# Decoder layer on eight cores: a new order of TensorE's work in self attention, and one maximum product behind every tile of cross attention

## The chip, the cores and the metric

The kernel runs on the 8 cores of one Trainium2 chip. Each core handles 4 of the 32 sequences by itself; nothing is exchanged between cores. The metric is the device time in microseconds of the slowest core.

## The reference

One decoder layer, normalized after each of its three parts. The core of what is computed:

```python
x = _layernorm(x + self_attention(x))          # 32 x 56 tokens of 128, 16 heads of 8, 4 key groups, causal
x = _layernorm(x + cross_attention(x, ctx))    # ctx: 32 x 1500 x 96; 8 heads of 64
x = _layernorm(x + mixture_of_experts(x))      # 8 experts, 2 per token, and a shared one
# each attention:
p = softmax(q @ k.T * scale)
out = (p @ v).reshape(b, t, c) @ W_out + bias
```

Everything is float32. The kernel folds the products of weights (`Wq` with `Wk`, `Wv` with `Wo`) once per call, and splits operands of the large products into a high and a low part, so that three fast products stand for one exact one.

## The kernel before, in words

The order of work on all engines is one list, `SCHEDULE`, made by `schedule()`. Each engine walks this list and issues those entries that it has a stage for, strictly in that order; semaphores tie the engines together. SyncE does the same with the loads. An entry such as `("S1", 0, 2)` is stage S1 of pair 0 (two sequences are a pair of 112 rows), part 2.

Self attention of a pair: `S0k`, `S0q` (keys and queries from `xt`, L480/L481 and L470), `S1` (four products whose row maxima VectorE takes, L488/L490 and L897), `S2` (the maxima transposed by TensorE, L499, and added to the queries, L903), `S3` (four scores, L507/L509, exponentials by ScalarE, L752), `S4` (value products, L517), `O` (transposes), `S5`, `S6` (output projection), `stats1` and `x1` (the first normalization: statistics on VectorE L920/L922, the reciprocal root on GpSimd L1091 and L1093, applied by VectorE L926 to `x_ln`), `S7` (its transpose, L547), `S8` (cross attention's queries, L556, split by ScalarE into `xq_hi`, by VectorE into `xq_lo`). The banks of PSUM go round in two lanes; `take` makes TensorE wait until a bank and its data are free, `freed` until an engine is through with a stage.

Beside it run the folded weights: `prod_qk` (L601, reads `p_whole`, where the load `x_wqk` landed) and `prod_vo` (L612), copied out by ScalarE as `qk_out` and `vo_out`, and the splits of loads: `ct` (context, 3 chunks per sequence), `v` (3 parts) and `w` (nine pieces of expert weights), each a copy by ScalarE (`ct_hi`, `v_hi`, `gu_hi`, L734) and a subtraction by GpSimd (`ct_lo` L1111, `v_lo` L1117, `gu_lo` L1123). `fill` issues products of zeros (L718) that nobody reads.

Cross attention of sequence n has 12 tiles t. For each, `scores` is three products (L643 to L645), `exp` is two exponentials per pair of tiles (L831 `p_hi`, L833 `p_whole`), `lo` their difference on VectorE (L954 `p_lo`), `sums` three products with the values (L658 to L660), four tiles behind. The row maxima of the next sequence come from 12 coarser products `max` (L622), each reduced by VectorE (L946 `mx`); two banks alternate, so product k waits until reduction k-2 is done. After the twelfth, `negm` (L949) and `mrow` (L566) put the maxima into the next sequence's queries. `paces` says how many `max` stand behind each tile. Pair 1's self attention is threaded between the tiles of sequence 0 by `lane`, and the maxima of sequence 0 stand in a stretch of their own ahead of its tiles.

Of the kernel before, what the change touches and what calls it, by code (L numbers as in the profile page):

```python
# [185 lines left out]
def bass_decoder_layer(nc, x_t, x_n, ctx_n, ctx_t, s_w, s_wp_t, s_bias, x_wqk, x_wvo, gate_w, w_all, consts, out):  # L186
    with ExitStack() as ctx:
# [263 lines left out]
        def _(pe):  # L451
# [621 lines left out]
        def _(pool):  # L1073
# [136 lines left out]
```

## Time and profile before

| | |
|---|---|
| time, median of 3 | 154.29 us (154.28 to 154.34) |
| the profiled execution | 154.33 us, span 152.5 us on the slowest core |
| cores 0 to 5 | 150.9 to 151.4 us |
| cores 6 and 7 | 152.5 us |
| busy: TensorE, VectorE, ScalarE, GpSimd | 90%, 70%, 60%, 45% of the span |

The span is the first to the last instruction of a core; the time of the whole execution is 1.83 us more. Everything below is from this one execution. Engines are written PE (TensorE), DVE (VectorE), ACT (ScalarE), POOL (GpSimd).

### The profile page before, as it was taken

The numbers are of one execution on the slowest core, as the hardware profiler recorded it, in microseconds if no ns is written. First come the engines' busy times: TensorE is split into PE (matmuls) and PEld (weight loads), VectorE is DVE, ScalarE is ACT, GpSimd is POOL, SyncE is SP. The second block draws the span as 40 slices with busy tenths as digits, with TensorE's granted clock in tenths as the row PEclk, the third lists the DMA queues.
The fourth block names the chain that finished last, engine by engine and source line by source line (L and its number), as shares of the span: only waits on it lengthen the run. The fifth ranks groups of instructions, "written<-read, shape, count | busy, mean of one in ns | idle before, by whom it ended". The sixth has DMA issues, their size and how long they took to land.

```text
span 152.5 us, 2216 instructions; the slowest of 8 cores (150.9 to 152.5 us)
## 1 busy us (share of the span) xinstructions
PE 136.9 (90%) x735; PEld 105.3 (69%) x735; DVE 106.3 (70%) x222; ACT 91.3 (60%) x164; POOL 68.8 (45%) x74
## 2 busy tenths in 40 slices
PE   6998987998979979988989999998999979999960
PEld 2875555745758858866868688896887858768850
DVE  0267371888498782899878987497467696798552
ACT  4465624555596768794968858858569423443420
POOL 8915353278499846645548494344530001301001
PEclk9999996899999999999999999999999999999997
DMA  6899951033842513204330002100000000000000
GB/s 134 167 221 150 194 165 65 4 102 98 225 138 59 151 53 101 53 0 120 136 106 0 0 0 85 71 0 0 0 0 0 4 0 2 2 0 3 17 0 15
DMA packets 4675, 10.07 MB, mean 66 GB/s; under 512 B 660, under 2 KB 2884, under 8 KB 4664
## 3 DMA queue, kind: packets, MB, share of 16 engines
q1 hardware_dynamic: 4520, 9.78, 25.5%
q10 hardware_dynamic: 144, 0.15, 0.4%
q8 instruction: 6, 0.10, 0.2%
q14 instruction: 5, 0.04, 0.1%
HBM read 9.81 MB, written 0.11 MB: 65 GB/s over the span
## 4 chain that ended last, share of the span: by engine, by line
PE 61%; DVE 26%; POOL 4%; issue 4%; ACT 2%; POOLq 0%; DVEq 0%
DVE mx L946 7%; PE ps_a L622 6%; DVE p_lo L954 6%; PE ps_u L658 5%; PE ps_u L659 5%; PE ps_u L660 5%; PE ps_b L643 4%; PE ps_b L644 4%; PE ps_b L645 4%; DVE r_ln L971 3%; PE ps_a L718 3%; PE ps_a L676 2%; PE ps_b L708 2%; PE ps_a L678 2%; PE ps_a L677 2%
## 5 line engine op out<-in xcount | busy, mean ns | idle before, releaser
L946 DVE TENSOR_REDUCE mx<-ps_a 112x1 f32<-112x500 f32 x48 | 31.1, 671 | 10.6 <-PE ps_a L622 10.3
L954 DVE TENSOR_TENSOR p_lo<-p_whole,p_hi 125x896 fp32r<-125x896 f32 x24 | 31.4, 1313 | 5.5 <-ACT p_whole L833 5.5
L831 ACT ACTIVATE p_hi<-ps_b 125x896 fp32r<-125x896 f32 x24 | 22.1, 920 | 17.6 <-PE ps_b L645 17.6
L833 ACT ACTIVATE p_whole<-ps_b 125x896 f32<-125x896 f32 x24 | 21.9, 914 | 0.0
L622 PE MATMUL ps_a<-ct_hi,xq_hi 96*112 96x500 f32 x48 | 19.8, 436 | 2.3 <-DVE mx L946 2.2
L1117 POOL TENSOR_TENSOR v_lo<-v_raw,v_hi 125x384 fp32r<-125x384 f32 x12 | 13.2, 1103 | 13.8 <-ACT v_hi L734 13.8
L658 PE MATMUL ps_u<-p_hi,v_hi 125*97 125x448 f32 x48 | 18.3, 381 | 0.7 <-DVE p_lo L954 0.7
L1111 POOL TENSOR_TENSOR ct_lo<-ct_raw,ct_hi 96x500 fp32r<-96x500 f32 x12 | 16.7, 1398 | 4.7 <-ACT ct_hi L734 4.7
L643 PE MATMUL ps_b<-xq_hi,ct_hi 97*125 97x448 f32 x48 | 18.0, 374 | 0.3 <-ACT p_whole L833 0.3
L644 PE MATMUL ps_b<-xq_lo,ct_hi 96*125 96x448 f32 x48 | 17.7, 368 | 0.0
L1091 POOL TENSOR_TENSOR rstd<-mv,eps 112x1 f32<-112x1 f32 x6 | 2.7, 458 | 33.0 <-DVE mv L922 33.0
L659 PE MATMUL ps_u<-p_lo,v_hi 125*97 125x448 f32 x48 | 17.6, 366 | 0.0
L660 PE MATMUL ps_u<-p_hi,v_lo 125*96 125x448 f32 x48 | 17.6, 366 | 0.0
L645 PE MATMUL ps_b<-xq_hi,ct_lo 96*125 96x448 f32 x48 | 17.5, 365 | 0.0
L1123 POOL TENSOR_TENSOR gu_lo<-w_raw,gu_hi 128x768 fp32r<-128x768 f32 x6 | 12.0, 1994 | 11.7 <-ACT gu_hi L734 11.7
L846 ACT ACTIVATE p_s<-ps_a 112x256 f32<-112x256 f32 x18 | 6.9, 385 | 12.9 <-PE ps_a L678 12.8
L622 PEld LDWEIGHTS ps_a<-ct_hi,xq_hi 96*112 96x112 f32 x48 | 8.5, 179 | 6.8 <-issue 5.7
L1123 POOL TENSOR_TENSOR wd_hl<-w_raw,wd_hl 128x768 fp32r<-128x768 f32 x3 | 7.9, 2636 | 7.6 <-ACT wd_hl L734 7.6
L643 PEld LDWEIGHTS ps_b<-xq_hi,ct_hi 97*125 97x125 f32 x48 | 8.9, 186 | 2.6 <-issue 0.7
L1037 DVE SCALAR_TENSOR_TENSOR ct_raw<-ps_a,wt,p_s 112x256 f32<-112x256 f32 x16 | 7.7, 482 | 4.2 <-ACT p_s L846 3.9
L644 PEld LDWEIGHTS ps_b<-xq_lo,ct_hi 96*125 96x125 f32 x48 | 9.0, 188 | 0.9
L645 PEld LDWEIGHTS ps_b<-xq_hi,ct_lo 96*125 96x125 f32 x48 | 9.0, 188 | 0.9
(224 smaller groups left out, 291.6 us busy)
## 6 DMA issues: line engine op xcount, KB each, us to landing
w_raw<-in_w_all SPq DMA_DIRECT2D x9, 384.0 KB, 3.4
ct_raw<-in_ctx_t SPq DMA_DIRECT2D x12, 187.5 KB, 6.0
v_raw<-in_ctx_n SPq DMA_DIRECT2D x4, 562.5 KB
p_whole<-in_x_wqk SPq DMA_DIRECT2D x1, 448.0 KB, 7.7
p_whole<-in_x_wvo SPq DMA_DIRECT2D x1, 448.0 KB, 11.5
cst<-in_consts SPq DMA_DIRECT2D x1, 180.0 KB, 3.1
sw<-in_s_w ACTq DMA_DIRECT2D x1, 145.5 KB, 2.9
xt<-in_x_t SPq DMA_DIRECT2D x1, 112.0 KB, 3.1
```

The lines of the kernel that those rows point to most:

```text
L622: mm(ps_a[k % 2][0:PT, 0:CHUNK], xq_hi[0:CX, n, r * PT:(r + 1) * PT], ct_hi[0:CX, s, chunk * CHUNK:(chunk + 1) * CHUNK], start=True, stop= ...
L643: mm(dst, ct_hi[:, s, keys], xq_hi[:, n, :], start=True, stop=False)
L644: mm(dst, ct_hi[0:CX, s, keys], xq_lo[:, n, :], start=False, stop=False)
L645: ins = mm(dst, ct_lo[:, s, keys], xq_hi[0:CX, n, :], start=False, stop=True)
L658: mm(ps_u[0:CX + 1, 0:XR], v_hi[0:KT, s, t, :], hi, start=(t == 0), stop=False, skip_group_check=True)
L659: mm(ps_u[0:CX + 1, 0:XR], v_hi[0:KT, s, t, :], lo, start=False, stop=False, skip_group_check=True)
L660: ins = mm(ps_u[0:CX, 0:XR], v_lo[0:KT, s, t, :], hi, start=False, stop=(t == NT - 1), skip_group_check=True)
L831: act_f(p_hi[use % 3][0:KT, :, :], src, ACT.Exp, scale=X_SCALE)
L833: act_f(p_raw[use % 2][0:KT, :, :], src, ACT.Exp, scale=X_SCALE).then_inc(exp_raw, 1)
L946: reduce(mx[:, r, chunk:chunk + 1], ps_a[k % 2][0:PT, 0:CHUNK], AX.X, ALU.max).then_inc(a_max, 1)
L954: tt(p_lo[use % 3][0:KT, :, :], p_raw[use % 2][0:KT, :, :], bits(p_hi[use % 3][0:KT, :, :]), ALU.subtract).then_inc(plo_set, 1)
L1123: ptt(lo, w_source(i), bits(hi), ALU.subtract).then_inc(w_pool, 1)
```

## The change

The entries of `SCHEDULE` are reordered; few operations are new. Six warm-up products instead of nine at the start, three new ones later. The three first transposes of pair 0's maxima become entries `T`, each after its own S1, into bank `ps_a[1]`. `prod_qk` leaves the S1 group. S4's products stand between S3's groups. `prod_vo` and `vo_out(0)` move behind S7 and S8. GpSimd's `residual` (L1099) is issued at `O` instead of ahead of everything. In cross attention, one `max` stands behind every tile from tile 1 of sequence 0 on, without a gap between sequences (9, 12, 12 products beside sequences 0, 1, 2 become 11, 12, 10); the second piece of weights after the prologue (`w` 2) moves from tile 0 to tile 1, `x1` of pair 1 from tile 4 to tile 3, `S8(1,1)` from sequence 1's tile 0 to sequence 0's tile 11.

```diff
-    add(("fill", 9, 0), ("S0k", 0), ("k_low", 0), ("masks", 0), ("S0q", 0), ("q_low", 0), ("masks", 1), ("S0k", 1),
-        ("S0q", 1), ("S1", 0, 0), ("S1", 0, 1), ("prod_qk", 0), ("S1", 0, 2), ("S1", 0, 3), ("ct", 0, 0), ("prod_qk", 1),
-        ("qk_out", 0), ("S2", 0), ("k_low", 1), ("q_low", 1), ("prod_qk", 2), ("ct", 0, 1))
-    groups("S3", 0, 0, 1, 2, 3)
-    add(("S1", 1, 0))
-    groups("S4", 0, 0, 1, 2, 3)
-    add(("prod_qk", 3), ("qk_out", 1), ("O", 0), ("ct", 0, 2), ("S1", 1, 1), ("S5", 0), ("S1", 1, 2), ("S6", 0),
-        ("stats1", 0), ("S1", 1, 3), ("prod_vo", 0), ("prod_vo", 1), ("vo_out", 0), ("x1", 0), ("S2", 1), ("S7", 0),
-        ("v", 0, 0), ("S8", 0, 0), ("S3", 1, 0), ("max", 0, 0), ("max", 0, 1), ("S8", 0, 1), ("w", 0))
-
-    between = {3: [("S3", 1, 1), ("xq_lo", 0, 0)], 4: [("v", 0, 1), ("S3", 1, 2)],
+    add(("fill", 6, 0), ("S0k", 0), ("k_low", 0), ("masks", 0), ("S0q", 0), ("q_low", 0), ("masks", 1), ("S0k", 1),
+        ("S0q", 1), ("S1", 0, 0), ("S1", 0, 1), ("S1", 0, 2), ("T", 0, 0), ("T", 0, 1), ("S1", 0, 3), ("fill", 1, 0),
+        ("T", 0, 2), ("fill", 1, 0), ("ct", 0, 0), ("S2", 0), ("k_low", 1), ("q_low", 1), ("ct", 0, 1), ("prod_qk", 0),
+        ("S3", 0, 0), ("S3", 0, 1), ("S3", 0, 2), ("S4", 0, 0), ("S3", 0, 3), ("S4", 0, 1), ("S1", 1, 0), ("S4", 0, 2),
+        ("S4", 0, 3), ("prod_qk", 1), ("qk_out", 0), ("ct", 0, 2), ("O", 0), ("S1", 1, 1), ("S5", 0), ("S1", 1, 2),
+        ("S6", 0), ("stats1", 0), ("S1", 1, 3), ("prod_qk", 2), ("prod_qk", 3), ("qk_out", 1), ("x1", 0), ("S2", 1),
+        ("fill", 1, 0), ("S7", 0), ("prod_vo", 0), ("S8", 0, 0), ("prod_vo", 1), ("v", 0, 0), ("max", 0, 0), ("max", 0, 1),
+        ("S8", 0, 1), ("vo_out", 0), ("w", 0))
+
+    between = {2: [("S3", 1, 0)], 3: [("S3", 1, 1), ("xq_lo", 0, 0)], 4: [("v", 0, 1), ("S3", 1, 2)],
...
-    ahead = 3
-    paces = {0: (0, 0, 1, 1, 1, 1, 1, 1, 1, 2), 1: (0, 1, 2, 1, 2, 1, 2, 1, 2), 2: (1, 1, 2, 1, 2, 1, 2, 1, 1)}
+    maxes = [(n, k) for n in range(1, B) for k in range(MAXES)][3:]
     lane = {(n, 10): [("mrow", n + 1)] for n in range(B - 1)}
-    lane |= {(0, 0): [("S5", 1)], (0, 2): [("S6", 1), ("stats1", 1)], (0, 4): [("x1", 1)], (0, 5): [("S7", 1)],
-             (0, 7): [("S8", 1, 0)], (0, 9): [("xq_lo", 1, 0)],
-             (1, 0): [("S8", 1, 1)], (1, 3): [("xq_lo", 1, 1)]}
+    lane |= {(0, 0): [("S5", 1)], (0, 2): [("S6", 1), ("stats1", 1)], (0, 5): [("S7", 1)],
+             (0, 7): [("S8", 1, 0)], (0, 8): [("xq_lo", 1, 0)],
+             (0, 11): [("S8", 1, 1)], (1, 2): [("xq_lo", 1, 1)]}
...
-    weights = {(0, 0): 2, (0, 5): 3, (0, 9): 4, (1, 3): 5, (1, 8): 6, (2, 3): 7, (2, 7): 8}
+    weights = {(0, 1): 2, (0, 5): 3, (0, 9): 4, (1, 3): 5, (1, 8): 6, (2, 3): 7, (2, 7): 8}
...
-            if n + 1 < B:
-                first, count = sum(paces[n][:t]) + (0 if n else ahead), sum(paces[n][t:t + 1])
-                add(*(("max", n + 1, k) for k in range(first, first + count)))
+            if t or n:
+                add(*(("max", *m) for m in maxes[:1]))
+                del maxes[:1]
...
+            def T(item, p, j):
+
+                if j == 0:
+                    pe.wait_ge(cst_ld, 16)
+                freed(pe, ("S1", p, j))
+                nc.tensor.transpose(bank_of(("S2", p))[:, j * PT:(j + 1) * PT], m_pl[p][0:PT, j, :], ident[0:PT, 0:PT])
```

The order of TensorE from pair 0's S1 to its first S3, before. L488/L490 are an S1, L601 `prod_qk`, L499 the transposes.

```order
L488 MATMUL ps_u<-mask_b,ident_b 112x448
L490 MATMUL ps_u<-k_s,q_s 112x448
L601 MATMUL ps_b<-p_whole 128x96 x2
L488 MATMUL side<-mask_b,ident_b 112x448
L490 MATMUL side<-k_s,q_s 112x448
L488 MATMUL ps_u<-mask_b,ident_b 112x448
L490 MATMUL ps_u<-k_s,q_s 112x448
L601 MATMUL ps_b<-p_whole 128x96 x2
L499 MATMUL side<-cst,m_pl 128x112 x4
L601 MATMUL ps_b<-p_whole 128x96 x2
L507 MATMUL ps_u<-mask_b,ident_b 112x448
```

The same place in the changed kernel. L723 is a warm-up product, L499 the transposes `T`, L504 the last transpose, L606 `prod_qk`.

```order
L488 MATMUL ps_u<-mask_b,ident_b 112x448
L490 MATMUL ps_u<-k_s,q_s 112x448
L488 MATMUL side<-mask_b,ident_b 112x448
L490 MATMUL side<-k_s,q_s 112x448
L499 MATMUL ps_a<-cst,m_pl 128x112 x2
L488 MATMUL ps_u<-mask_b,ident_b 112x448
L490 MATMUL ps_u<-k_s,q_s 112x448
L723 MATMUL ps_a<-wd_hl 128x512
L499 MATMUL ps_a<-cst,m_pl 128x112
L723 MATMUL ps_a<-wd_hl 128x512
L504 MATMUL ps_a<-cst,m_pl 128x112
L606 MATMUL ps_b<-p_whole 128x96 x2
```

No product that reads the loaded weights stands between the S1 any longer, and one transpose instead of four is left behind the last maximum.

The order of ScalarE over the first tiles of sequence 0, before: `o_t` is S5 of pair 1, `gu_hi` is `w` 2, `p_hi` and `p_whole` the exponentials of tiles 0 and 1.

```order
L734 ACTIVATE o_t<-side 128x112
L734 ACTIVATE gu_hi<-w_raw 128x768
L831 ACTIVATE p_hi<-ps_b 125x896
L833 ACTIVATE p_whole<-ps_b 125x896
L734 ACTIVATE ct_hi<-ct_raw 96x500
```

The same place in the changed kernel:

```order
L739 ACTIVATE o_t<-side 128x112
L836 ACTIVATE p_hi<-ps_b 125x896
L838 ACTIVATE p_whole<-ps_b 125x896
L739 ACTIVATE gu_hi<-w_raw 128x768
L739 ACTIVATE ct_hi<-ct_raw 96x500
```

The copy of the weights now follows the first two exponentials. GpSimd's order at this place is the same before and after (the subtraction `gu_lo` of these weights, then the two operations on `rstd` of pair 1, shown with the line numbers of the changed kernel):

```order
L1128 TENSOR_TENSOR gu_lo<-w_raw,gu_hi 128x768
L1096 TENSOR_TENSOR rstd<-mv,eps 112x1
L1098 TENSOR_TENSOR rstd<-rstd,nhalf 112x1
```

So the two operations on `rstd` stand behind a subtraction whose input comes later than before.

## Rows read from the trace of the kernel before

**Rows 1.** Cores: span and mean granted TensorE clock.
```profile
core 4: 151.3 us, clock 0.996
core 7: 152.5 us, clock 0.983
```
**Rows 2.** Core 7 by microsecond: PE busy (instructions), granted clock, DMA share, GB/s.
```profile
24.00:25.00 1.00, 1.00 (x8) 0.67 0.29 98
...
27.00:28.00 1.00, 1.00 (x8) 0.62 0.06 16
```
**Rows 3.** Timeline, PE, core 7: the first scores of cross attention.
```profile
39.10 0.56 PE L643 MATMUL ps_b<-xq_hi,ct_hi 97*125 97x448 f32 x1
```
**Rows 4.** Timeline, PE, core 4: the same product.
```profile
37.84 0.56 PE L643 MATMUL ps_b<-xq_hi,ct_hi 97*125 97x448 f32 x1
```
**Rows 5.** Chain of waits, core 7, first 13 us: start, us, what.
```profile
1.32 4.02 PE ps_a L718 x9
5.98 1.64 PE ps_u L470 x8
...
12.35 0.61 PE side L499 x4
12.99 0.64 DVE q_hm L903
```
**Rows 6.** Timeline, ACT, core 1: the copies of the query weights.
```profile
4.49 0.71 ACT L734 ACTIVATE p_s<-sw 128x128 f32<-128x128 f32 x3 [1.82 <-DMA sw<-in_s_w]
```
**Rows 7.** Timeline, PE, core 5: the first `prod_qk`.
```profile
9.84 0.68 PE L601 MATMUL ps_b<-p_whole 64*128 64x96 f32 x4 [0.72 <-DMA p_whole<-in_x_wqk]
```
**Rows 8.** Timeline, POOL, core 7: the two residual additions.
```profile
13.11 0.87 POOL L1099 TENSOR_TENSOR x_rows<-xn,bias 112x128 f32<-112x128 f32 x2 [5.04 <-DMA bias<-in_s_bias]
```
**Rows 9.** Timeline, ACT, core 4: the copy of S8(0,1).
```profile
26.95 0.54 ACT L734 ACTIVATE xq_hi<-side 96x448 fp32r<-96x448 f32 x1 [1.14 <-PE side L556]
```
**Rows 10.** Waits of PE, core 7, 39 to 98 us: total us, times, longest.
```profile
PE ps_a L622 <- DVE mx L946: 1.4, 3, 0.6
PE side L566 <- DVE negm L949: 1.1, 1, 1.1
PE side L547 <- DVE x_ln L926: 0.7, 1, 0.7
PE ps_u L658 <- DVE p_lo L954: 0.7, 1, 0.7
PE ps_b L643 <- ACT p_whole L833: 0.3, 1, 0.3
```
**Rows 11.** Timeline, ACT, core 7: weights' copy and first exponential.
```profile
40.37 0.84 ACT L734 ACTIVATE gu_hi<-w_raw 128x768 fp32r<-128x768 f32 x1
41.10 0.91 ACT L831 ACTIVATE p_hi<-ps_b 125x896 fp32r<-125x896 f32 x1
```
**Rows 12.** Timeline, POOL, core 7.
```profile
21.80 0.19 POOL L1091 TENSOR_TENSOR rstd<-mv,eps 112x1 f32<-112x1 f32 x1 [1.32 <-DVE mv L922]
...
41.28 1.83 POOL L1123 TENSOR_TENSOR gu_lo<-w_raw,gu_hi 128x768 fp32r<-128x768 f32 x1 [2.24 <-ACT gu_hi L734]
...
44.20 0.56 POOL L1093 TENSOR_TENSOR rstd<-rstd,nhalf 112x1 f32<-112x1 f32 x1
...
55.47 2.81 POOL L1123 TENSOR_TENSOR gu_lo<-w_raw,gu_hi 128x768 fp32r<-128x768 f32 x1 [2.21 <-ACT gu_hi L734]
```
**Rows 13.** Timeline, DVE, core 7.
```profile
44.79 0.41 DVE L926 TENSOR_SCALAR x_ln<-side,mv,rstd 112x128 f32<-112x128 f32 x1
...
55.49 1.08 DVE L954 TENSOR_TENSOR p_lo<-p_whole,p_hi 125x896 fp32r<-125x896 f32 x1
```
**Rows 14.** Timeline, PE, core 7: S7 of pair 1.
```profile
45.35 0.29 PE L547 MATMUL side<-cst,x_ln 112*128 112x112 f32 x1 [0.70 <-DVE x_ln L926]
```
**Rows 15.** Core 0 at the end: PE busy, granted clock, DMA.
```profile
147.00:148.00 1.00, 0.00 (x0) 0.93 0.00 0
148.00:149.00 1.00, 0.00 (x0) 0.50 0.00 0
```

More of the change, by code:

```diff
@@ L97, in schedule @@
     add(("mrow", 0), ("max", 1, 2), ("fill", 2, 2))
-    ahead = 3
-    paces = {0: (0, 0, 1, 1, 1, 1, 1, 1, 1, 2), 1: (0, 1, 2, 1, 2, 1, 2, 1, 2), 2: (1, 1, 2, 1, 2, 1, 2, 1, 1)}
+    maxes = [(n, k) for n in range(1, B) for k in range(MAXES)][3:]
     lane = {(n, 10): [("mrow", n + 1)] for n in range(B - 1)}
-    lane |= {(0, 0): [("S5", 1)], (0, 2): [("S6", 1), ("stats1", 1)], (0, 4): [("x1", 1)], (0, 5): [("S7", 1)],
-             (0, 7): [("S8", 1, 0)], (0, 9): [("xq_lo", 1, 0)],
-             (1, 0): [("S8", 1, 1)], (1, 3): [("xq_lo", 1, 1)]}
-    after = {(3, 0): [("Y", 0, 0)], (3, 1): [("Y", 0, 1)], (3, 2): [("Y", 0, 2), ("stats2", 0)], (3, 4): [("x2", 0)],
+    lane |= {(0, 0): [("S5", 1)], (0, 2): [("S6", 1), ("stats1", 1)], (0, 5): [("S7", 1)],
+             (0, 7): [("S8", 1, 0)], (0, 8): [("xq_lo", 1, 0)],
+             (0, 11): [("S8", 1, 1)], (1, 2): [("xq_lo", 1, 1)]}
+    after = {(0, 3): [("x1", 1)], (3, 0): [("Y", 0, 0)], (3, 1): [("Y", 0, 1)], (3, 2): [("Y", 0, 2), ("stats2", 0)], (3, 4): [("x2", 0)],
              (3, 5): [("X2T", 0)], (3, 7): [("logits", 0)], (3, 9): [("gate", 0, 0)], (3, 10): [("gate", 0, 1)],
              (3, 11): [("gate", 0, 2)]}
-    weights = {(0, 0): 2, (0, 5): 3, (0, 9): 4, (1, 3): 5, (1, 8): 6, (2, 3): 7, (2, 7): 8}
+    weights = {(0, 1): 2, (0, 5): 3, (0, 9): 4, (1, 3): 5, (1, 8): 6, (2, 3): 7, (2, 7): 8}
     for n in range(B):
@@ L333, in bank_of @@
                 return ((ps_a[0], ps_a[1]), (ps_u, ps_b[1][:, 0, :]))[item[1]][item[2] - 1]
+            if item == ("S2", 0):
+                return ps_a[1]
             if SCHEDULE.index(item) >= PROLOGUE:
@@ L368, in max_of @@
         def max_of(n, k):
-            if n:
+            if n % 2:
                 return k % ROWS, k // ROWS
@@ L492, in S1 @@
                               skip_group_check=True))
+            def T(item, p, j):
[3 more added lines that the diff above has]
+                nc.tensor.transpose(bank_of(("S2", p))[:, j * PT:(j + 1) * PT], m_pl[p][0:PT, j, :], ident[0:PT, 0:PT])
             def S2(item, p):
                 bank = take(item)
-                if p == 0:
-                    pe.wait_ge(cst_ld, 16)
-                for j in range(SJ):
+                for j in range(SJ) if p else (SJ - 1,):
                     ins = nc.tensor.transpose(bank[:, j * PT:(j + 1) * PT], m_pl[p][0:PT, j, :], ident[0:PT, 0:PT])
@@ L618, in maxima @@
                 (r, chunk), s = max_of(n, k), n % 2
-                pe.wait_ge(xq_hi_set, 1 if n == 0 and k < 6 else 2 * (n // 2 + 1))
+                pe.wait_ge(xq_hi_set, 2 * (n // 2) + (1 if n % 2 == 0 and k < 6 else 2))
                 pe.wait_ge(cthi_set, CHUNKS * n + chunk + 1)
@@ L718, in fill @@
                     mm(ps_b[0][:, stage - 1, :] if stage else ps_a[0][:, :], warm[:, 0:128], warm[:, :], start=True, stop=True)
-            stages = {"S0q": S0q, "S0k": S0k, "S1": S1, "S2": S2, "S3": S3, "S4": S4, "O": O, "S5": S5, "S6": S6, "S7": S7,
+            stages = {"S0q": S0q, "S0k": S0k, "S1": S1, "T": T, "S2": S2, "S3": S3, "S4": S4, "O": O, "S5": S5, "S6": S6, "S7": S7,
                       "S8": S8, "mrow": mrow, "Y": Y, "X2T": X2T, "logits": logits, "prod_qk": prod_qk,
@@ L1131, in logits @@
                 ptt(g8[:, 1, :], euler[:, :], g8[:, 0, :], ALU.pow).then_inc(gate_exp, 1)
-            stages = {"S0k": residual, "stats1": norm_of, "stats2": norm_of, "out": norm_of, "x1": x1, "ct": split_ct,
+            stages = {"O": residual, "stats1": norm_of, "stats2": norm_of, "out": norm_of, "x1": x1, "ct": split_ct,
                       "v": split_v, "w": split_w, "logits": logits}
```

## The prediction

> **What bounds the kernel now.** I read the spans and clocks of the cores first. Two cores end 1.2 us behind the rest, at a lower mean clock [rows 1], and the slowest core is the time. The clock by microsecond shows where: on core 7 TensorE fell from its high level (1.00, 2.4 GHz) to its low one (0.50, 1.2 GHz) at about 24.3 us and stayed there until about 27.8, behind a stretch in which it did small products and transposes between waits [rows 2]; core 4 kept the high level. Both reach the first scores of cross attention 1.26 us apart [rows 3, 4], and the gap is the same at the end. So the slowest core's 152.5 is the undisturbed 151.3 plus this fall.
>
> Then the chain of waits. In the first 39 us it alternates between TensorE, VectorE and ScalarE: a short product, a reduction, a copy [rows 5]. It is a latency chain, and each step taken out of it counts in full. From 39 to 98 us TensorE is nearly always busy, and what it waits for is the list in [rows 10]: 4.2 us in seven waits. Whatever takes from or adds to that list moves the end; behind 98 us nothing is changed.
>
> **The change, part by part.**
>
> *Start.* Nine warm-ups take 4.02 us at the low level, 0.43 to 0.45 each, and end at 5.34 [rows 5]; six end at 3.9. The next product then waits for loads and memsets, to about 4.15 on core 7. The query product also waits for ScalarE's three copies, which end at 5.2 on core 1, whose load is the latest [rows 6]. So this starts 0.6 (core 1) to 1.0 us (core 7) earlier. It ran at the low level before (1.64 for 8 in [rows 5]) and will again; the second pair's products now fall into the low level too and stand in TensorE's queue ahead of the first S1, which gives back 0.2 to 0.5. First S1: 0.5 to 0.7 earlier.
>
> *S1 and the transposes.* Between the second and the third S1 stands `prod_qk`, and on core 5 TensorE stops 0.72 us there for its load, then takes some 0.6 for it [rows 7]. With it gone the third S1 goes as soon as the first reduction is through: 0.2 us earlier on core 7, where the load was there in time, over 1 on core 5. Four transposes (0.61, [rows 5]) shrink to one behind the last maximum (an S7, one transpose of the same form, takes 0.29, [rows 14]): 0.3. The two new warm-ups lie in the wait for reductions. Sum to the addition at L903 (12.99 on core 7): 0.8 on the core with the latest load, 1.1 on core 7. I take 0.85 for the slowest.
>
> *S3 and S4.* The same products fill TensorE until the last S4, only in another order: nothing. *Residual.* One addition is 0.43 (half of [rows 8]). It now stands behind `ct_lo` of chunk 2 on GpSimd and would be ready at about the moment S6 wants it: +0.07, bounds 0 and 0.4. *prod_qk and prod_vo behind S1(1,3), S7 and S8* lie in TensorE's waits for `x_ln`, `x1t` and `xq_hi`: 0.
>
> *vo_out.* The fill behind `max(0,2)` waits for `vo_out(0)`, which is now behind the copy of S8(0,1) on ScalarE (ends at 27.5 on core 4, [rows 9]). TensorE stands in front of that fill for about 0.5 us, then the next `max`, with VectorE reducing without a pause at this point, comes that much later: +0.5 (bounds 0.2 and 0.7).
>
> *The clock fall at 24 us.* A warm-up, two `prod_vo` groups and two `prod_qk` groups now fill the place behind which it fell. I expect it gone: -1.25 on the slowest core.
> Together the first scores come 0.85 + 1.25 - 0.57 = 1.55 earlier on the slowest core.
>
> *x1 of pair 1.* Here the change costs. S7(1) waits for `x_ln`, that for `rstd`, and `rstd` stands on GpSimd behind `gu_lo` of `w` 2 [rows 12, 14]. Before, the weights' copy went ahead of the first exponentials (40.37); now behind them. In core 7's old times: the exponentials start at 40.85, end at 42.55 (two of 0.9, [rows 11]), the copy ends at 43.3, `gu_lo` runs from 43.3 instead of 41.28. VectorE's first `p_lo` starts just then too. Where `gu_lo` and a `p_lo` started together, the first took 2.81 instead of 1.83 and the other 1.08 [rows 12, 13]. So `gu_lo` ends at 46.1, `rstd` at 46.9 (0.19 and 0.56, [rows 12], and the steps between), `x_ln` at 47.3 (0.41, [rows 13]), S7 starts at 47.45 instead of 45.35. VectorE stands in front of `x_ln` meanwhile (it is now ahead of the reduction of tile 3), so the next `max` waits 0.35 more. TensorE: idle from 44.6 to 48.05 with one transpose in it, some 3.1 us, where it was 0.3 + 0.7 [rows 10]: +2.1.
> The Trainium skill (GPSIMD Engine Reference, Key points) says the same of the cause: GpSimd shares its SBUF interfaces with VectorE, and they contend when VectorE has two SBUF inputs, as `p_lo` has. Were there no such contention, S7 would start at 46.5 and this term would be +1.2.
>
> *One max per tile.* The three waits on `mx` (1.4) stand where two or three `max` follow each other; with one per tile VectorE has 2 x 0.6 + 1.1 to 2.1 us of work in two tiles against TensorE's 2.9: they go, -1.4. The wait for `negm` of sequence 1 (1.1) shrinks to about 0.2, because TensorE comes later by itself: -0.9. For sequences 2 and 3 the last maximum is one tile later than before and `mrow` has 2.1 us from the start of tile 9 while VectorE needs 2.2 to 3.2: +0.8 for both (bounds 0 and 2), against the 0.7 on `p_lo` that I let go. Cross attention in all: 2.1 - 1.4 - 0.9 + 0.1 = about 0 (range -1 to +1).
>
> *The clock behind the x1 stall.* At the end of core 0 TensorE's last product is before 147.0, and the clock falls at about 147.9 [rows 15], and on core 7 it fell with waits of under half a microsecond between small products. A stop of 3 us is longer than any in the middle of this trace; waits of 1.1 [rows 10] left the clock alone. I expect it to fall on most cores. Core 7's fall cost 1.26. Here TensorE is the bound: half a stretch of 3.4 us (as long as that fall lasted) is 1.7, less the 0.25 that `negm` then costs no more: +1.45, bounds 0 and 2.8 (two such stretches).
>
> Sum against the profiled span: 152.5 - 1.55 + 0 + 1.45 = 152.4; with the 1.83 around it 154.2 (the profiled execution's 154.33 is 0.04 above the median). No change that can be told: a measurement of this kernel tells about 0.2% (0.3 us) from none.
>
> **Rivals.**
> - *No fall of the clock behind the stall* (for it: the wait of 1.1 had none; against: the end of core 0). Then 152.4 - 1.45 = 150.95, time 152.8.
> - *A shorter stall*: `gu_lo` and `p_lo` miss each other, S7 at 46.5, 0.9 less: 153.3 with a fall.
> - *Slower: the low level lasts longer than once.* The stall is split between a part before the fall and a part after it, in which TensorE still does nothing; on such a core the low level would not end at once. It decides from the moment one of eight cores falls early in the stall; another stretch costs 1.2: 155.4. At the start the same can happen, since six warm-ups leave a pause before the first product: the first S1 group at the low level costs 0.7. Nothing in the trace excludes either.
> - *The fall at 24 us stays* in spite of the new products: +1.25, 155.4. The Trainium skill (TensorE: Matmul & The Clock Gate, Part 4) holds that transposes do not count as busy the same way as matmuls; five stand in the stretch ahead of the fall. By that rule the fall goes now, since matmuls come between them, and stays only if the waits themselves made it.
>
> **How the numbers follow.** My forecast 154.2 (own range 153.7 to 154.8): 0.45. No fall: 0.25. Shorter stall: 0.10. Low level longer, or the old fall stays: 0.20. Faster by over 0.2% (under 154.0): 0.25 + 0.09 + a quarter of 0.45 = 0.46. Slower (over 154.6): 0.20 + 0.13 = 0.33. Same: 0.21. Range 152.6 to 155.6: from the case without a fall to the longer low level.
>
> **What would show it.** L903 of pair 0 at 11.9 instead of 12.99 on core 7; no third S1 that waits for a load; full clock between 22 and 28 us on all cores; a stop of 0.5 us ahead of a fill near 26; `gu_lo` of `w` 2 starting 2 us later against the first scores and taking 2.8; a wait of PE on `x_ln` of over 2 us, then 0.50 in the clock for some 3 us; no waits on `mx` of two in a row. I am wrong if `rstd` comes as early as before, if the clock holds through the stall, or if the waits for `negm` grow beyond 1 us each.

## The result: 3.3% slower

The changed kernel takes 158.97 us (median of 10 runs, 158.63 to 160.57); the kernel before, beside it on the same chip, 154.33 us. The ratio is **1.033, 95% interval 1.029 to 1.037**. I had forecast 154.2 us, with 152.6 to 155.6 as the range. Medians are over all executions of a kernel, ratios over those in which neither half of the chip was disturbed.

The profiled execution took 159.02 us. Its cores (span, mean granted clock), beside [rows 1]:

```profile
core 4: 157.2 us, clock 0.968
core 5: 154.3 us, clock 0.977
```

Even the fastest core (154.1) is 3.2 us behind the fastest of before (150.9), and the slowest, core 4, has lost 4.7 us against the slowest of before (152.5). Where, by landmarks of the program on the two slowest cores (before: core 7; after: core 4; the start of the named instruction):

| stretch | before | after | difference | I had forecast |
|---|---|---|---|---|
| start to the query addition `q_hm` | 12.99 | 13.50 | +0.51 | -0.85 |
| `q_hm` to the transposes O | 5.26 | 6.91 | +1.65 | 0 |
| O to S8(0,0) | 5.71 | 5.91 | +0.20 | +0.07 |
| S8(0,0) to the first scores | 15.14 | 14.87 | -0.27 | -0.75 |
| first scores to S7 of pair 1 | 6.25 | 8.25 | +2.00 | +2.1 |
| S7 to the first `mrow` | 10.37 | 12.02 | +1.65 | } -0.65 |
| first to third `mrow` | 39.42 | 38.27 | -1.15 | } |
| third `mrow` to the end | 57.40 | 57.49 | +0.09 | 0 |
| span | 152.5 | 157.2 | +4.7 | -0.1 |

The forecast of the two rows joined by a brace is -1.4 and -0.9 for waits that go, +0.1 for those that come, +1.45 for the clock and, so that the column adds up to my sum, the 0.1 by which I rounded cross attention.

**The start.** Timeline of TensorE, after, core 4 (start us, us, engine, line, op, out<-in, tile, shape, count, and the idle time ahead with what ended it), beside [rows 5]:

```profile
1.32 2.74 PE L723 MATMUL ps_a<-wd_hl 128*128 128x512 bf16 x6 [1.32 <-POOL wd_hl L1080]
...
4.27 0.74 PE L480 MATMUL side<-xt,sw 128*128 128x112 f32 x2 [0.21 <-DMA xt<-in_x_t]
...
5.06 2.03 PE L470 MATMUL ps_u<-xt,p_s 128*128 128x112 f32 x8
...
7.57 2.03 PE L470 MATMUL ps_b<-xt,p_s 128*128 128x112 f32 x8
...
9.46 0.88 PE L490 MATMUL side<-k_s,q_s 128*112 128x448 f32 x1
...
11.13 0.53 PE L490 MATMUL side<-k_s,q_s 128*112 128x448 f32 x1
```

Six warm-ups end at 4.06, and the first product does start 0.87 us earlier than the 5.14 of before. But the query product takes 2.03 us both times, where before the second one took 1.12 on every core, and the first S1 takes 0.88 instead of 0.53. The same place on core 7 of before, for the second query product:

```profile
7.81 1.12 PE L470 MATMUL ps_b<-xt,p_s 128*128 128x112 f32 x8
```

I take this for the low level (1.2 GHz), held until about 11 us. It is inferred from the durations alone: the column of the granted clock reads 1.00 in all these microseconds. On cores 1, 3 and 5 the second query product took 1.12, and the additions `q_hm` came there at 11.26 to 11.65; on the five others it took 1.91 to 2.03, and `q_hm` came at 12.96 to 13.58.

**The value products.** Again core 4, TensorE, the rows of S4 (L522) with S3(0,3) and S1(1,0) between them:

```profile
15.94 0.94 PE L522 MATMUL ps_a<-p_s,v_s 112*32 112x448 f32 x2
...
16.80 0.40 PE L512 MATMUL side<-mask_b,ident_b 112*112 112x448 bf16 x1
...
17.34 0.94 PE L522 MATMUL ps_a<-p_s,v_s 112*32 112x448 f32 x2
...
18.73 0.95 PE L522 MATMUL ps_a<-p_s,v_s 112*32 112x448 f32 x4
```

S4 of one group takes 0.94 us, and S4 of two groups 0.95. Nothing overlaps a lone one: the next score group starts when it is nearly through. Before, all four groups stood in one row (core 7):

```profile
16.38 1.14 PE L517 MATMUL ps_a<-p_s,v_s 112*32 112x448 f32 x8
```

**ScalarE ahead of cross attention.** TensorE's wait on `vo_prod` and its copy on ScalarE, after, core 4, beside [rows 9]:

```profile
30.55 0.39 PE L723 MATMUL ps_b<-wd_hl 128*128 128x512 bf16 x1 [0.40 <-ACT vo_prod L739]
```

```profile
29.91 0.58 ACT L739 ACTIVATE vo_prod<-ps_b 96x512 f32<-96x512 f32 x1
```

**The fall at 24 us is gone.** The same microseconds as [rows 2], after, core 4 (PE busy and instructions, granted clock, DMA):

```profile
24.00:25.00 1.00, 0.80 (x8) 1.00 0.44 150
...
27.00:28.00 1.00, 0.97 (x9) 1.00 0.00 0
```

No core has the low level between the start and 48 us. The first scores start at 41.19 (beside [rows 3, 4]).

**The stall of x1.** Timeline of core 4: ScalarE, then VectorE and GpSimd, then TensorE, beside [rows 11 to 14]:

```profile
44.54 0.84 ACT L739 ACTIVATE gu_hi<-w_raw 128x768 fp32r<-128x768 f32 x1
...
45.31 1.08 DVE L959 TENSOR_TENSOR p_lo<-p_whole,p_hi 125x896 fp32r<-125x896 f32 x1
45.46 2.60 POOL L1128 TENSOR_TENSOR gu_lo<-w_raw,gu_hi 128x768 fp32r<-128x768 f32 x1 [3.98 <-ACT gu_hi L739]
...
48.02 0.19 POOL L1096 TENSOR_TENSOR rstd<-mv,eps 112x1 f32<-112x1 f32 x1
...
48.29 0.56 POOL L1098 TENSOR_TENSOR rstd<-rstd,nhalf 112x1 f32<-112x1 f32 x1
...
48.88 0.41 DVE L931 TENSOR_SCALAR x_ln<-side,mv,rstd 112x128 f32<-112x128 f32 x1 [2.49 <-POOL rstd L1098]
...
49.44 0.42 PE L552 MATMUL side<-cst,x_ln 112*128 112x112 f32 x1 [2.83 <-DVE x_ln L931]
```

TensorE has nothing from 46.61 to 49.44. Behind that the clock falls (core 4 by microsecond, columns as above):

```profile
48.00:49.00 1.00, 0.00 (x0) 0.66 0.00 0
49.00:50.00 1.00, 0.42 (x1) 0.50 0.83 187
...
54.00:55.00 1.00, 1.00 (x4) 0.50 0.41 49
55.00:56.00 1.00, 1.00 (x6) 0.93 0.82 301
```

All eight cores fall at 48 to 50.5 us. Six stay at the low level for 3.4 us; cores 4 and 7, the two slowest, for 6.8. Their stretches from S7 to the first `mrow` are 12.02 and 11.85, those of the six others 11.23 to 11.25.

**The other waits of cross attention.** All waits of TensorE, core 4, 41 to 99.8 us, beside [rows 10]: `mx` fell from 1.4 to 0.2, `negm` from 1.1 to 0.2, `p_lo` from 0.7 to nothing. The gain of one maximum per tile is there, and the stall has eaten it.

```profile
PE side L552 <- DVE x_ln L931: 2.8, 1, 2.8
PE ps_u L663 <- ACT u_s L739: 0.9, 2, 0.4
PE side L571 <- DVE negm L954: 0.2, 1, 0.2
PE ps_a L627 <- DVE mx L951: 0.2, 1, 0.2
```

### The profile page after: what moved, and what is told of

It is laid out like the page before. It is cut to its first block, busy times and chain, and to the rows that moved or that the text cites. A ratio compares the mean times of both kernels' runs of the same rounds, so it can differ in the third digit from the quotient of the medians.

```text
span 157.2 us, 2215 instructions; the slowest of 8 cores (154.1 to 157.2 us)
## 1 busy us (share of the span) xinstructions
PE 141.4 (90%) x733; PEld 107.2 (68%) x735; DVE 105.0 (67%) x222; ACT 91.1 (58%) x164; POOL 70.4 (45%) x74
## 4 chain that ended last, share of the span: by engine, by line
PE 63%; DVE 17%; ACT 7%; issue 4%; POOL 4%; DMA 2%; POOLq 0%; DVEq 0%
PE ps_u L663 6%; PE ps_a L627 6%; PE ps_u L664 5%; PE ps_u L665 5%; PE ps_b L648 4%; PE ps_b L650 4%; PE ps_b L649 4%; DVE r_ln L976 3%; DVE mx L951 3%; DMA xt<-in_x_t 2%; ACT p_hi L836 2%; PE ps_a L681 2%; PE ps_a L683 2%; PE ps_b L713 2%; PE ps_a L682 2%
## 5 line engine op out<-in xcount | busy, mean ns | idle before, releaser
L951 DVE TENSOR_REDUCE mx<-ps_a 112x1 f32<-112x500 f32 x48 | 31.7, 671 | 16.1 <-PE ps_a L627 15.8
L959 DVE TENSOR_TENSOR p_lo<-p_whole,p_hi 125x896 fp32r<-125x896 f32 x24 | 29.8, 1243 | 2.3 <-ACT p_whole L838 2.3
L1116 POOL TENSOR_TENSOR ct_lo<-ct_raw,ct_hi 96x500 fp32r<-96x500 f32 x12 | 17.3, 1446 | 16.7 <-ACT ct_hi L739 16.7
L627 PE MATMUL ps_a<-ct_hi,xq_hi 96*112 96x500 f32 x48 | 20.8, 438 | 1.1 <-DVE mx L951 0.8
L1122 POOL TENSOR_TENSOR v_lo<-v_raw,v_hi 125x384 fp32r<-125x384 f32 x12 | 14.2, 1186 | 14.7 <-ACT v_hi L739 14.7
L663 PE MATMUL ps_u<-p_hi,v_hi 125*97 125x448 f32 x48 | 18.8, 392 | 0.9 <-ACT u_s L739 0.9
L1128 POOL TENSOR_TENSOR gu_lo<-w_raw,gu_hi 128x768 fp32r<-128x768 f32 x6 | 12.7, 2110 | 8.7 <-ACT gu_hi L739 8.7
L1096 POOL TENSOR_TENSOR rstd<-mv,eps 112x1 f32<-112x1 f32 x6 | 1.9, 314 | 32.7 <-DVE mv L927 32.7
L663 PEld LDWEIGHTS ps_u<-p_hi,v_hi 125*97 125x97 f32 x48 | 8.2, 170 | 2.9 <-issue 1.4
L664 PEld LDWEIGHTS ps_u<-p_lo,v_hi 125*97 125x97 f32 x48 | 8.2, 171 | 2.4
```

The costliest lines, as they stand in the source:

```text
L627: mm(ps_a[k % 2][0:PT, 0:CHUNK], xq_hi[0:CX, n, r * PT:(r + 1) * PT], ct_hi[0:CX, s, chunk * CHUNK:(chunk + 1) * CHUNK], start=True, stop= ...
L663: mm(ps_u[0:CX + 1, 0:XR], v_hi[0:KT, s, t, :], hi, start=(t == 0), stop=False, skip_group_check=True)
L664: mm(ps_u[0:CX + 1, 0:XR], v_hi[0:KT, s, t, :], lo, start=False, stop=False, skip_group_check=True)
L951: reduce(mx[:, r, chunk:chunk + 1], ps_a[k % 2][0:PT, 0:CHUNK], AX.X, ALU.max).then_inc(a_max, 1)
L959: tt(p_lo[use % 3][0:KT, :, :], p_raw[use % 2][0:KT, :, :], bits(p_hi[use % 3][0:KT, :, :]), ALU.subtract).then_inc(plo_set, 1)
L1128: ptt(lo, w_source(i), bits(hi), ALU.subtract).then_inc(w_pool, 1)
```

## Experiments: one edit of the change undone

The theory after the result: four places that have nothing to do with each other, the single value products (1.65 us), the clock at the start, the late copy `w` 2 with the fall behind it, and a wait ahead of cross attention. The rival: one common cause, the clock. The kernel before ran beside each experiment, with medians of 154.28 to 154.35 us.

**Value products together.**

```diff
-        ("S3", 0, 0), ("S3", 0, 1), ("S3", 0, 2), ("S4", 0, 0), ("S3", 0, 3), ("S4", 0, 1), ("S1", 1, 0), ("S4", 0, 2),
+        ("S3", 0, 0), ("S3", 0, 1), ("S3", 0, 2), ("S3", 0, 3), ("S1", 1, 0), ("S4", 0, 0), ("S4", 0, 1), ("S4", 0, 2),
```

> The changed kernel with the four value products of S4 back in one row behind S3 and S1(1,0). Theory (column concurrency): a lone S4 product took 0.9 us from its start to the next product, four in a row took 1.1 together, so spreading them cost 1.65 us between L908 and the O transposes; together they give it back: 6.9 us from L908 to O shrink to 5.3, and the time falls by 1.2 to 1.7 us against the changed kernel. Rival (order makes no difference, TensorE waited for exponentials there): the distance stays above 6.5 and the time within 0.4 us.

Measured: 157.23 us (156.94 to 157.84), ratio to before 1.023 (1.016 to 1.029). The stretch from `q_hm` to O went from 6.91 to 5.24 us on all eight cores. TensorE, core 4:

```profile
16.69 1.12 PE L522 MATMUL ps_a<-p_s,v_s 112*32 112x448 f32 x8
```

All eight products of four groups take 1.12 us, while spread over three places they take 0.94, 0.94 and 0.95. Each group writes another 32 of `ps_a`'s partitions (the shape `112*32`). That groups in a row run side by side, and alone each pays for itself, is read off these durations. 2.83 - 1.12 = 1.71 is the whole loss of the stretch (1.67).

**Nine warm-ups again.**

```diff
-    add(("fill", 6, 0), ("S0k", 0),
+    add(("fill", 9, 0), ("S0k", 0),
```

> The changed kernel with nine warm-ups at the start. Theory (the pause behind six warm-ups keeps the clock low): on the cores that stayed at the low level until about 10.9 us it rises by 7.7 again, L908 comes at 12.3 or earlier on all cores instead of up to 13.6, and the slowest core gains about 1 us. Rival (the late start of the first products is worth more than the clock): L908 within 0.3 us of 13.5 or later.

Measured: 158.22 us (157.99 to 158.28), ratio 1.028 (1.022 to 1.034). `q_hm` came at 11.58 to 12.57, so the slowest core gained 1.0 there; of it 0.75 arrived in the time. Core 5, which has the slowest start:

```profile
1.32 4.02 PE L723 MATMUL ps_a<-wd_hl 128*128 128x512 bf16 x9 [1.32 <-POOL wd_hl L1080]
...
5.79 1.81 PE L470 MATMUL ps_u<-xt,p_s 128*128 128x112 f32 x8
...
7.79 1.12 PE L470 MATMUL ps_b<-xt,p_s 128*128 128x112 f32 x8
```

The first product starts 0.86 us later than on core 4 of the changed kernel, and yet the second query product ends at 8.91 instead of 9.60 there.

**`w` 2 at tile 0 again.**

```diff
-    weights = {(0, 1): 2, (0, 5): 3, (0, 9): 4,
+    weights = {(0, 0): 2, (0, 5): 3, (0, 9): 4,
```

> The changed kernel with the second piece of weights back at tile 0. Theory (rstd queued behind gu_lo): S7(1) comes 6.3 to 6.6 us behind the first scores instead of 8.25, the wait on x_ln falls from 2.8 to under 1.2 us, the clock never falls behind it, and the time falls by 3 us or more. Rival (x1 at tile 3 is what stalls VectorE and TensorE): the wait stays above 2 us.

Measured: 156.33 us (156.1 to 156.62), ratio 1.016 (1.010 to 1.022): the largest single effect, 2.6 us, though less than the 3 that I expected. Core 4, GpSimd, then VectorE, then TensorE:

```profile
41.15 1.84 POOL L1128 TENSOR_TENSOR gu_lo<-w_raw,gu_hi 128x768 fp32r<-128x768 f32 x1 [1.88 <-ACT gu_hi L739]
...
42.95 1.27 POOL L1096 TENSOR_TENSOR rstd<-mv,eps 112x1 f32<-112x1 f32 x1
...
43.09 1.08 DVE L959 TENSOR_TENSOR p_lo<-p_whole,p_hi 125x896 fp32r<-125x896 f32 x1
...
45.45 0.29 PE L552 MATMUL side<-cst,x_ln 112*128 112x112 f32 x1 [0.93 <-DVE x_ln L931]
```

`gu_lo` is through in 1.84 before `p_lo` starts; now the tiny `rstd` lies beside `p_lo` and takes 1.27 instead of 0.19. The wait is 0.93 instead of 2.83, and only two of eight cores fall behind it. Where they don't, the stretch from S7 to the first `mrow` is 9.68 us; where they do, 11.24. So one low level of 3.4 us costs 1.56 here, and the double one of core 4 in the changed kernel 2.34 (12.02 less 9.68).

**Without the warm-up behind the third maximum.**

```diff
-        if k in (2, 5, 6, 8, 9, 10):
+        if k in (5, 6, 8, 9, 10):
```

> The changed kernel without the one warm-up behind max(0,2). Theory (that product waits for vo_out, now behind S8's copy): the first scores come 14.2 us or less behind S8 instead of 14.86, and the time falls by 0.5 to 0.7 us. Rival (VectorE sets the pace here anyway): less than 0.2 us, with the wait moved to the next max.

Measured: 158.66 us (158.63 to 168.01), ratio 1.031 (1.024 to 1.039). The stretch from S8 to the first scores lost only 0.1. The wait had moved one entry on (core 4):

```profile
29.75 0.40 PE L512 MATMUL ps_b<-mask_b,ident_b 112*112 112x448 bf16 x1 [0.75 <-ACT p_s L757]
```

The warm-up is only the first of TensorE's entries to need what ScalarE has not done yet; take it away and the next one waits.

## Experiments: one edit of the change made alone

**The value products spread, in the kernel before** (the first diff reversed).

> The kernel before with one edit of the change: the value products S4 of pair 0 stand between the score groups S3. Theory (a group of four S4 runs side by side in 1.1 us, four single ones take 0.9 each): the stretch from the query addition L903 to the second pair's outer product grows from 5.26 us by 1.65 on every core, the time from 154.3 to 155.9. Rival, my prediction's term (the order costs nothing): the stretch stays at 5.3 and the time at 154.3. In between, 155.1, would mean that half of the cost came with something else of the change.

Measured: 155.69 us (154.95 to 158.96), ratio 1.009 (1.006 to 1.013). The stretch is 6.91 to 6.93 us on all cores, 5.25 before. The five cores that did not fall end at 152.8 to 153.1, against 150.9 to 151.4 before. Three of eight cores fell at 25 us in the profiled execution, two of eight in that of before; that the median rises by 1.36 and not by 1.65 is left to which cores fall, and that is not shown.

**Six warm-ups in the kernel before** (the second diff reversed).

> The kernel before with six warm-ups instead of nine and nothing else. My prediction's term: the first products start 0.6 to 1.0 us earlier, L903 comes at 12.4 instead of 12.99 on the slowest core, time 153.8. Theory after the result: the pause behind the shorter row of warm-ups keeps TensorE at its low level for the first S1 groups on most cores, L903 comes 0 to 0.5 later than before, time 154.3 to 154.8.

Measured: 154.19 us (153.9 to 161.77), ratio 0.999 (0.996 to 1.003). Neither number was hit, and the profile shows two effects that cancel. Core 4, and then core 2:

```profile
4.98 2.03 PE L470 MATMUL ps_u<-xt,p_s 128*128 128x112 f32 x8
...
7.49 2.03 PE L470 MATMUL ps_b<-xt,p_s 128*128 128x112 f32 x8
```

```profile
4.99 1.17 PE L470 MATMUL ps_u<-xt,p_s 128*128 128x112 f32 x8
...
6.34 1.12 PE L470 MATMUL ps_b<-xt,p_s 128*128 128x112 f32 x8
```

The same product at the same moment runs at one level on one core and at the other on the next. Six of eight cores kept the low level and had `q_hm` at 13.48 to 13.76 (up to 0.8 later than the slowest of before); but in the profiled execution none of the eight fell at 24 us, and the slowest core ended at 152.3, nearly as before (152.5). The mean clocks say the same of the other executions: in the seven that count for the ratio no core is below 0.988, while of 54 such executions of the kernel before, taken beside the experiments, 42 have a core at 0.984 or less, the mark of such a fall. So the shorter row of warm-ups alone, with every product in its old place, also goes without the fall at 24 us.

**The cross-attention part in the kernel before, with `w` 2 at tile 0.** One maximum per tile, `x1` behind tile 3, and the order of the maxima that belongs to it (`max_of`).

> The kernel before with the change's whole cross-attention part (one maximum per tile, x1 of pair 1 behind the scores of tile 3, order of the maxima), but the weights' copy w 2 left at tile 0 as before. Theory: the late copy alone makes the stall, so S7 of pair 1 comes 6.3 to 6.5 us behind the first scores with a wait under 1 us, there is no low level behind it on most cores, and the smoother maxima save 0.65 between the first and second mrow and 0.5 between the second and third: time 153.2. Rival: moving x1 behind the scores and one maximum per tile make the wait by themselves: S7 over 7.5 behind the first scores, and 155 or more.

Measured: 152.89 us (151.57 to 154.44), **ratio 0.993 (0.989 to 0.997)**: faster, though by under 1%. S7 comes 6.47 us behind the first scores with a wait of 0.9. In the profiled execution no core falls and the slowest ends at 149.8; in most of the others one or more cores end at about 151 with a mean clock of 0.976, the mark of one fall. S7 to the first `mrow` is 9.7 us (10.37 before). TensorE's waits, core 4:

```profile
PE side L546 <- DVE x_ln L925: 0.9, 1, 0.9
...
PE ps_a L621 <- DVE mx L945: 0.3, 1, 0.3
PE side L565 <- DVE negm L948: 0.2, 1, 0.2
```

So the idea in the cross-attention part is worth 1.4 us by the medians and 1.1 by the ratio; the place of one copy, 2.6 us, turned it into a loss.

**The products moved, in the kernel before.** `prod_qk` 2 and 3 behind the last S1 of pair 1, a warm-up ahead of S7, `prod_vo` around S8; `vo_out` still early.

> The kernel before with two edits of the change ahead of cross attention: prod_qk 2 and 3 stand behind the last S1 of pair 1, the two prod_vo and a warm-up around S7 and S8 of pair 0. Theory (these products keep TensorE from the stretch of small work behind which its clock fell at 24 us): no core has a low level between 20 and 30 us, where before one to three of eight had; S8 comes 0.2 us and the first maximum behind it 0.3 us later, the slowest core ends 0.8 earlier, time 153.5. Rival (the fall is left to chance, or the change took it away by its other timing): at least one core falls at 23 to 26 us and the time is 154.5 or more.

Measured: 154.54 us (153.65 to 155.71), ratio 1.003 (1.000 to 1.006). No core fell at 24 us. But one fell at 13.5, where `prod_qk` 2 had stood between S2 and S3 (core 4 by microsecond):

```profile
13.00:14.00 1.00, 0.46 (x2) 0.75 1.07 114
14.00:15.00 1.00, 1.00 (x4) 0.50 1.00 103
...
17.00:18.00 1.00, 1.00 (x10) 1.00 1.05 243
```

In three of the twelve executions no core has a mean clock below 0.989, and they took 153.65 to 153.72 us; in the nine others at least one core is at 0.984 or less, and the profiled one alone shows where. So the products seem to keep the clock up where they stand and to leave a hole where they stood; the second half rests on one core. They also cost something: 0.08 us from O to S8 (S8's input `x1t` was there at 23.29 on core 0, while four `prod_vo` products ran until 23.60) and 0.28 from S8 to the first scores, on every core. Neither of the two expectations had the fall at 13.5 us.

## Experiments: the clock behind the stall, and ScalarE's order

**Holding the clock.** The stall stays, but TensorE has products of zeros to do in it (`fill` writes them to `ps_u`):

```diff
-    lane |= {..., (0, 5): [("S7", 1)],
+    lane |= {..., (0, 5): [("fill", 12, 3), ("S7", 1)],
```

> The changed kernel with twelve warm-up products (2.6 us at the high level) in TensorE's stream ahead of S7 of pair 1, in the place where it waited for x_ln; the stall of the chain stays. Theory (the stop made the clock fall, 3.4 or 6.8 us at the low level): no fall behind 48 us, the stretch from S7 to the first mrow shrinks from 12.0 to 9.7 on the slowest core, time 156.6 (between 155.8 and 157.3). Rival (the fall has another cause, or what follows is bound by VectorE): the stretch stays within 0.5 of 12.0, time 158.5 or more.

Measured: 156.84 us (156.69 to 157.56), ratio 1.016 (1.010 to 1.023). Core 2, TensorE, and its clock:

```profile
46.71 2.77 PE L723 MATMUL ps_u<-wd_hl 128*128 128x512 bf16 x12
...
49.69 0.29 PE L552 MATMUL side<-cst,x_ln 112*128 112x112 f32 x1 [0.22 <-DVE x_ln L931]
```

```profile
49.00:50.00 1.00, 0.76 (x4) 1.00 0.59 101
50.00:51.00 1.00, 0.72 (x4) 1.00 0.74 289
```

S7 comes as late as ever (8.24 us behind the first scores), yet the stretch behind it is 9.68 to 9.70 us on all cores instead of 11.24 or 12.02. Twelve useless products are worth 2.1 us. This separates the stop itself (2.0) from what it does to the clock (1.5 or 2.3).

**The score group back** ahead of the two first maxima, in the changed kernel (its entry behind the third maximum goes):

```diff
-        ("S8", 0, 0), ("prod_vo", 1), ("v", 0, 0), ("max", 0, 0), ("max", 0, 1),
+        ("S8", 0, 0), ("prod_vo", 1), ("v", 0, 0), ("S3", 1, 0), ("max", 0, 0), ("max", 0, 1),
```

> The changed kernel with the score group S3 of pair 1 that it put behind the third maximum moved back ahead of the two first maxima, and nothing else. Theory (its exponential now comes behind vo_prod and the copies of w 0 on ScalarE, and the next score group waits 0.75 us for it): TensorE's waits on p_s go, the stretch from the first S8 to the first scores shrinks from 14.86 to 14.1, time 158.2. Rival, my prediction's term (the wait for vo_prod itself costs): the stretch stays over 14.6 and the time at 158.8 or more.

Measured: 159.06 us (158.06 to 161.53), ratio 1.031 (1.024 to 1.038); the stretch from S8 to the first scores 15.1 instead of 14.86. My theory fell: it got longer. The time itself tells nothing here, as 158.06 to 161.53 spans that of the changed kernel. Core 0, ScalarE and TensorE:

```profile
28.33 0.58 ACT L739 ACTIVATE vo_prod<-ps_b 96x512 f32<-96x512 f32 x1
...
28.97 0.39 PE L723 MATMUL ps_b<-wd_hl 128*128 128x512 bf16 x1 [0.80 <-ACT vo_prod L739]
```

The score group delays the second S8, so `xq_hi` and `vo_prod` behind it come later, and the warm-up now waits 0.80 instead of 0.40.

**The same with `vo_prod`'s copy back** ahead of `v`'s.

```diff
-        ("S8", 0, 0), ("prod_vo", 1), ("v", 0, 0), ("S3", 1, 0), ("max", 0, 0), ("max", 0, 1),
-        ("S8", 0, 1), ("vo_out", 0), ("w", 0))
+        ("S8", 0, 0), ("prod_vo", 1), ("vo_out", 0), ("v", 0, 0), ("S3", 1, 0), ("max", 0, 0), ("max", 0, 1),
+        ("S8", 0, 1), ("w", 0))
```

> As the kernel with the score group moved back, and vo_prod's copy for the first half also back ahead of v's, so that all of ScalarE's order in this stretch is that of before. Theory: the stretch from the first S8 to the first scores is that of before, 14.0, whatever of the 0.86 the score group alone did not take away; time 158.1. Rival: over 14.5, which would mean that the warm-up ahead of S7 or the products between S7 and S8 cost the time, not ScalarE's order.

Measured: 158.45 us (158.32 to 160.78), ratio 1.027 (1.021 to 1.033); the stretch 14.28. So the two edits give back 0.58 (14.86 to 14.28), and 0.28 stay, the same that the moved products cost in the kernel before. That is the whole 0.86. Nearly all of the 0.58 is the late `vo_prod`: with its copy early and the score group behind the second S8 (the last experiment) the stretch is 14.33. The term of my prediction on `vo_out` was right after all, and what I had overlooked were the products.

## Experiments: a kernel that beats both

**The four first edits together.**

> The changed kernel with the four single edits tried so far together: value products in one group, nine warm-ups, w 2 at tile 0, no warm-up behind the third maximum. Theory (the parts add up): 158.97 less 1.7, 0.75, 2.6 and 0.1 is 153.8, between 153.3 and 154.4, S7 waits 0.9 us. Rival (they share one cause, the clock): the low levels come elsewhere and the time stays above 155.

Five executions took 152.71 to 164.48 us, with 155.81 as the median. Only 152.71 and 152.93 are of the kind over which ratios are formed, and there is no ratio for so few. These two are a microsecond below the sum of the single gains. One of eight cores fell behind the stop for x1 in the profile, for 3.4 us:

```profile
core 7: 151.1 us, clock 0.977
```

**With ScalarE's order of before as well.** Its diff against the changed kernel is the four edits but for the last, and those of the kernel with the score group and `vo_prod` back.

> What the experiments leave of the change: transposes behind their own maxima, the products out of S1 and between S7 and S8, one maximum per tile and x1 behind tile 3, with nine warm-ups, the value products in one group, w 2 at tile 0 and ScalarE's order ahead of cross attention as before. Theory: L903 at 11.6 to 12.6 (12.99 before), no low level at 24 us, 5.25 and 14.0 us for the two next stretches, S7 waits 0.9, 0.65 and 0.5 less between the mrows: time 151.3, between 150.8 and 152.3, faster than before by 1.9%. Rival (the gains at the start are lost in the next wait, or a low level comes behind the stop for x_ln): 152.9, as the kernel before with the cross-attention part alone, or more.

Measured: **151.86 us (151.62 to 152.15), ratio 0.985 (0.981 to 0.988)**. `q_hm` at 11.57 to 12.54, no low level on any core between the start and 146 us, all spans 148.9 to 149.8.

**The first score group later**, behind the second S8.

> The best version so far with the first score group S3 of pair 1 behind the second S8 of pair 0 instead of ahead of the two first maxima. Theory (prod_vo and the score group together delay the first maximum, and ScalarE's copies no longer wait behind its exponential): the stretch from the first S8 to the first scores shrinks from 14.29 to 14.0, time 151.55. Rival (the score group's exponential then stands behind the copies of w 0, and the next score group waits): 14.6 or more and 152.2.

Measured: **151.73 us (151.70 to 151.78), ratio 0.984 (0.982 to 0.986)**, the fastest here, by less than can be told from the one above. The stretch from S8 to the first scores stayed at 14.3, so its place is worth nothing, and both of the expected numbers are wrong.

Of the cores that never fell, the last one of the kernel before ends at 151.4, that of the kernel with the cross-attention part alone at 149.8, and these at 149.8 and 149.9. So the new order ahead of cross attention gives next to nothing on such a core (-0.4 to `q_hm`, +0.2 to S8, +0.3 to the scores). What it gives is that no core falls: the median of the kernel with the cross-attention part alone, 152.89, is 1.2 us above this one. The kernel before has two times as well: in 12 of the 54 executions named above no core has such a low clock, and these took 153.1 to 153.7 us. Against them the gain is about 1.5 us, and the rest of the 2.6 is falls that no longer happen.

## Why the prediction was wrong

I forecast 154.2 and no change; it is 158.97. The steps, in the order of the prediction:

- **Start, forecast -0.85 us on the slowest core, measured +0.51: wrong.** The failing term is the price of the low level. The first query product had taken 1.83 before (the 1.64 in [rows 5] is only its part on the chain) and now took 2.03. I saw that the second one would run at the low level too, but gave back only "0.2 to 0.5" for it; it took 0.91 longer than on core 7 of before, and the two first S1 0.35 and 0.27. The slower rival named this for S1 alone (0.7). The order of S1 and the transposes was right: with nine warm-ups `q_hm` comes at 12.57 at the latest instead of 12.99, a gain of 0.42 for my 0.5. So the loss is that of the six warm-ups, 1.0 on the slowest core. Three cores did gain at least what I had forecast (`q_hm` 0.87 to 1.61 earlier than on the same cores of before), but the slowest core counts.
- **S3 and S4, "only in another order: nothing": wrong by 1.65 us, the largest miss.** I took each product's cost as its own. The rows of before showed otherwise: eight query products of 112 columns took 1.12 us, and the eight of S4, with 448 columns each, 1.14, a quarter of what that pace would make of them one after another. Single groups need 0.94 each. The loss is shown by undoing it (-1.67) and by doing it alone (+1.66).
- **Residual, forecast +0.07:** of the 0.20 from O to S8, the moved products alone give 0.08, so about 0.1 is left for it and the rest of the order there. It was not run by itself.
- **prod_qk and prod_vo in TensorE's waits, forecast 0: measured 0.08 + 0.28.** The waits are there, but four products (0.67) are longer than the rest of the wait that they fill: `x1t` was ready and TensorE was not.
- **vo_out, +0.5: right** (0.53 to 0.58), in the way given.
- **The clock fall at 24 us, -1.25: the size was right, the cause is not shown.** A fall had cost 1.14 on the way to the first scores, and no core fell there in the profile of any kernel with the moved products, with six warm-ups or nine. But none fell with six warm-ups alone either, and the changed kernel has both. The Trainium skill (TensorE: Matmul & The Clock Gate, Part 4) holds that transposes do not count as busy the same way as matmuls. The changed kernel, with matmuls between its transposes, agrees; the kernel with six warm-ups alone, with the transposes and products in their old order, had no fall without them. Whether the products or the shorter waits did it, no run here tells apart. What the products' old place would lose I had not asked, and one core fell at 13.5 us when they were moved alone.
- **Stall of x1, +2.1: right** (2.00). `gu_lo` took 2.60 beside a `p_lo`; apart from it 1.84, with `w` 2 back at tile 0. The Trainium skill (GPSIMD Engine Reference, Key points) says that GpSimd shares its SBUF interfaces with VectorE and that they contend when VectorE has two SBUF inputs; both rows agree.
- **One maximum per tile, -2.2: measured -1.85** (S7 to the first `mrow` 9.68 without a fall, against 10.37; then -1.15). Right in kind, 0.35 too much.
- **The clock behind the stall, +1.45: the fall came on all eight cores, and one stretch costs 1.56.** But the two slowest cores had it twice as long, 2.34 in all on core 4. That was my slower rival, to which I had given, with another case, 0.20. In all six profiled executions with this stop of 2.8 us at least one of eight cores had the double length, one to seven of them, so with the time that of the slowest it was the likely case.

The misses are 1.36 (start), 1.65 (S4), 0.4 (moved products), 0.9 (double low level), 0.35 (maxima) and 0.1 at the end; together 4.8, the distance from my -0.1 to the measured +4.7. The two largest are the failing steps: S3 and S4 priced at "nothing", and a start priced as a gain; the third, 0.9, is the low level behind the stall, priced at one length of it. The range, built from the falls of the clock in the middle of the kernel, held neither.

Open: why at the start, with the same products at the same moments, one core has the high level and the next has not, and why the low level lasts 3.4 us on one core and 6.8 on another. The experiments show when it is at risk, not what decides it.

## What to carry to other kernels

Before moving products apart, look whether a row of the profile holds several that together take hardly longer than one; here narrow products that write different partitions belonged together. A product that fills a wait can also hold the clock, so a moved one may have two prices, one where it comes to stand and one where it stood. A stop that can't be avoided can be worth filling with products of zeros (2.1 us here). With eight cores, price each chance of a lower clock by the slowest core: a gain on seven of them is none.

## What the runs showed of the hardware

- Two fp32 value products into 32 partitions (one S4 group) take 0.94 us, four into two such sets 0.95, eight into four 1.12.
- With nine warm-ups the second query product took 1.12 or 1.13 us on all 64 cores of the eight profiled kernels that had them; with six, which end at 4.06 us, it took 1.6 to 2.03 on 37 of the 64 cores of the other eight. On the slowest core the shorter row cost 1.0 us in the changed kernel. The column of the granted clock read 1.00 all the while.
- A stop of TensorE of 2.8 us was followed by a fall on all eight cores in all six kernels that had it unfilled, one of 0.9 us by a fall on none, one or two; the low level lasted 3.4 or 6.8 us.
- GpSimd's `rstd` of 112 values took 0.19 us alone and 1.27 beside VectorE's `p_lo`; its subtraction of 128x768 took 1.84 alone and 2.60 beside it.
